# One tile loop for a routed expert layer: fixed experts in the first tiles, earlier zeroing of the token lists, two more tiles routed by VectorE

### Which function is being tuned?

```python
x = x + tanh(g_xattn) * xattn(layernorm(x), ctx)
h = layernorm(x)
scores = sqrt(softplus(h @ router_w.T))            # [2048, 32]
_, idx = top_k(scores + expert_bias, 4)
p = take(scores, idx); p = p / (p.sum(-1) + 1e-20)
def swiglu(h, wg, wu, wd):                         # inner width 128
    g, u = clip(h @ wg.T, -7, 7), clip(h @ wu.T, -7, 7)
    return silu(g) * u @ wd.T
out = sum over the token's 4 experts of p_e * swiglu(h, expert e) + swiglu(h, shared expert)
x = x + tanh(g_ffn) * out
```

### What was edited?

The six early tiles and the rest become one loop of 111 tiles; its first 12 steps carry 16 routing slots each, and the tables of tiles are worked out step by step in the later ones. The shared tiles and the first tile of each expert (`FIXED` = 48 tiles) have experts known beforehand, so their loads and weights need no names. In these the gate and up weights stand in TensorE and the tokens move, so that the hidden layer comes out turned; its transpose and copy go. The first 128 rows of each region are zeroed in the attention, with two regions in one transfer, and every scatter waits for that. An expert's last tile starts 128 rows ahead of its count (not below 0), and the table of places is corrected by three VectorE operations. Tiles 13 and 14 are routed on VectorE, as tile 15 was. The final adds go over two tiles in turn; there are four result buffers and five load buffers in place of three and four.

```diff
-        SCATTERS = [[121 + (6 if tiles[-1] < LAST - 1 else 2) * n for n in range(len(tiles) * K)] for tiles in GROUPS]
+        SCATTERS = [[121 + (2 if g >= FIRST_OWN else 4 if g == FIRST_OWN - 1 else 6) * n for n in range(len(tiles) * K)] for g, tiles in enumerate(GROUPS)]
...
-            def turn_hidden(j):
-                pe.wait_ge(t_hid, j + 1)
-                pe.wait_ge(t_hcopy, j if j < EARLY else j - 1)
-                nc.tensor.transpose(hidden_bank(j)[:, 0:P], hid[:, j % R, :], ident[:]).then_inc(t_hturn, 1)
-
-            def gate_up(j):
-                pe.wait_ge(t_clip, j if j < EARLY else j - 1)
-                pe.wait_ge(t_copy, j + 1)
-                for c in range(C):
-                    w = W[:, bass.ds(expert_of[j], 1), c * 2 * I:(c + 1) * 2 * I].rearrange("p o f -> p (o f)")
-                    ins = nc.tensor.matmul(gate_up_bank(j)[:, 0:2 * I], xgT[:, j % NXT, c, :], w, start=(c == 0), stop=(c == C - 1))
-                ins.then_inc(t_gu, 1)
-
             def name_expert(j):
                 kind, g = TILES[j]
-                if kind == "shared":
-                    pe.wait_ge(expert_in[0], 16)
-                    expert_of[j] = 0
+                if j < FIXED:
+                    for n in range(2):
+                        pe.wait_ge(expert_in[n], 16 * ((E + 2 - n) // 2) if kind == "expert" else 16)
                 else:
-                    pe.wait_ge(expert_in[0], 16 * ((E + 2) // 2))
-                    pe.wait_ge(expert_in[1], 16 * ((E + 1) // 2))
                     pe.wait_ge(expert_out, 1)
+                    pe.wait_ge(keys_raw, len(GROUPS))
                     expert_of[j] = nc.tensor.value_load(expert_i[0:1, g:g + 1], min_val=1, max_val=E)
 
+            def weights_of(j, start, stop):
+                if j < FIXED:
+                    kind, g = TILES[j]
+                    return W[:, g + 1 if kind == "expert" else 0, start:stop]
+                return W[:, bass.ds(expert_of[j], 1), start:stop].rearrange("p o f -> p (o f)")
+
+            def gate_up(j):
+                pe.wait_ge(t_clip, j - 1)
+                pe.wait_ge(t_copy, j + 1)
+                if j < FIXED:
+                    for half in range(2):
+                        for c in range(C):
+                            start = (2 * c + half) * I
+                            ins = nc.tensor.matmul(gate_up_bank(j)[:, half * P:(half + 1) * P], weights_of(j, start, start + I),
+                                                   xgT[:, j % NXT, c, :], start=(c == 0), stop=(c == C - 1))
+                else:
+                    for c in range(C):
+                        ins = nc.tensor.matmul(gate_up_bank(j)[:, 0:2 * I], xgT[:, j % NXT, c, :],
+                                               weights_of(j, c * 2 * I, (c + 1) * 2 * I), start=(c == 0), stop=(c == C - 1))
+                ins.then_inc(t_gu, 1)
+
+            def turn_hidden(j):
+                if j >= FIXED:
+                    pe.wait_ge(t_hid, j + 1)
+                    pe.wait_ge(t_hcopy, turned_until(j - 1))
+                    nc.tensor.transpose(bank(4 + j % 2)[:, 0:P], hid[:, j % R, :], ident[:]).then_inc(t_hturn, 1)
+
...
             def down(j):
-                kind, g = TILES[j]
-                pe.wait_ge(t_hcopy, j + 1)
+                pe.wait_ge(t_hid, j + 1)
+                pe.wait_ge(t_hcopy, turned_until(j + 1))
                 pe.wait_ge(t_out, tiles_until(j - 1, "expert"))
                 pe.wait_ge(t_shared, tiles_until(j - 1, "shared"))
-                w = W[:, bass.ds(expert_of.pop(j), 1), 2 * C * I:FE].rearrange("p o f -> p (o f)")
-                nc.tensor.matmul(bank(6 + j % 2)[:, 0:D], hidT[:, j % R, :], w, start=True, stop=True).then_inc(t_down, 1)
-
-            def tiles(start, stop, beside):
-                for i in range(start, stop + LAGS - 1):
-                    for lag, part in ((0, turn_rows), (5, turn_hidden), (2, gate_up), (1, name_expert), (6, down)):
-                        if start <= i - lag < stop:
-                            part(i - lag)
-                    beside()
-
-            def slots():
-                for _ in range(12):
-                    slot()
-
-            tiles(0, EARLY, slots)
-            pe.wait_ge(t_clip, EARLY)
+                turned_rows = hid[:, j % R, :] if j < FIXED else hidT[:, j % R, :]
+                nc.tensor.matmul(bank(6 + j % 2)[:, 0:D], turned_rows, weights_of(j, 2 * C * I, FE),
+                                 start=True, stop=True).then_inc(t_down, 1)
+                expert_of.pop(j, None)
+
+            tables = tensor_tables()
+            for i in range(len(TILES) + LAGS - 1):
+                for lag, part in ((0, turn_rows), (5, turn_hidden), (2, gate_up), (1, name_expert), (6, down)):
+                    if 0 <= i - lag < len(TILES):
+                        part(i - lag)
+                if i < ROUTE_STEPS:
+                    for _ in range(ROUTE_SLOTS):
+                        slot()
+                else:
+                    next(tables, None)
...
-            n, own = len(tiles), g == len(GROUPS) - 1
+            n, own = len(tiles), g >= FIRST_OWN
...
+            nc.vector.tensor_scalar(last_start, count, float(P), 0.0, ALU.subtract, ALU.max)
...
+            vstep(nc.vector.scalar_tensor_tensor(out=named, in0=region0[:], scalar=s1[:, 0:1], in1=last_start,
+                                                 op0=ALU.is_equal, op1=ALU.mult))
...
+            nc.vector.scalar_tensor_tensor(out=row_i, in0=expert_i, scalar=float(REGION), in1=post_bank[0:1, P:2 * P],
+                                           op0=ALU.mult, op1=ALU.add).then_inc(expert_out, 1)
+            yield from vector_places()
...
+            vstep(nc.vector.tensor_scalar(edge, ntile, float(P), -float(P), ALU.mult, ALU.add))
+            vstep(nc.vector.tensor_tensor(delta, edge, last_start, ALU.subtract))
...
+            vstep(nc.vector.tensor_tensor(behind, rank_of, edge.unsqueeze(1).broadcast_to([P, NT, E]), ALU.is_ge))
+            yield
+            vstep(nc.vector.tensor_tensor(behind, behind, delta.unsqueeze(1).broadcast_to([P, NT, E]), ALU.mult))
+            yield
+            vstep(nc.vector.tensor_tensor(row_of, row_of, behind, ALU.add))
+            yield
...
-                dve.wait_ge(t_hturn, j + 1)
-                dve.wait_ge(t_down, j - R + 1)
-                nc.vector.tensor_copy(hidT[:, j % R, :], hidden_bank(j)[:, 0:P]).then_inc(t_hcopy, 1)
+                if j >= FIXED:
+                    dve.wait_ge(t_hturn, turned_until(j + 1))
+                    dve.wait_ge(t_down, j - R + 1)
+                    nc.vector.tensor_copy(hidT[:, j % R, :], bank(4 + j % 2)[:, 0:P]).then_inc(t_hcopy, 1)
...
-            def add_rows(t):
-
-                dve.wait_ge(yg_in[t], 16 * K)
-                dve.wait_ge(t_shared, t + 1)
+            added = [0]
+
+            def add_rows(tiles):
+
                 for k in range(K):
-                    m = t * K + k
-                    dve.wait_ge(row_added, m)
-                    nc.vector.scalar_tensor_tensor(out=x_sb[:, t, :], in0=yg[m], scalar=share[:, t, k:k + 1],
-                                                   in1=x_sb[:, t, :], op0=ALU.mult, op1=ALU.add).then_inc(row_added, 1)
-
-            def tiles(start, stop, beside):
-                for i in range(start, stop + LAGS - 1):
-                    for lag, part in ((5, hidden_copy), (2, clip), (3, hidden), (6, shared_add)):
-                        if start <= i - lag < stop:
-                            part(i - lag)
-                    beside(i)
-
-            def slots(i):
-                for _ in range(12):
-                    slot()
-
-            tiles(0, EARLY, slots)
-            vector_find_tiles()
-            places = vector_places()
+                    for t in tiles:
+                        dve.wait_ge(yg_in[t if t < SURE else SURE + (t - SURE) // 2], 16 * K * len(tiles))
+                        dve.wait_ge(t_shared, t + 1)
+                        dve.wait_ge(row_added, added[0] - len(tiles) + 1)
+                        nc.vector.scalar_tensor_tensor(out=x_sb[:, t, :], in0=yg[t * K + k], scalar=share[:, t, k:k + 1],
+                                                       in1=x_sb[:, t, :], op0=ALU.mult, op1=ALU.add).then_inc(row_added, 1)
+                        added[0] += 1
+
 
 
             sure_at = {NT + min(E * (t + 1) + 14, NTILE) + LAGS - 1: t for t in range(SURE)}
-
-            def beside(i):
-                next(places, None)
+            tables = vector_find_tiles()
+            for i in range(len(TILES) + LAGS - 1):
+                for lag, part in ((5, hidden_copy), (2, clip), (3, hidden), (6, shared_add)):
+                    if 0 <= i - lag < len(TILES):
+                        part(i - lag)
+                if i < ROUTE_STEPS:
+                    for _ in range(ROUTE_SLOTS):
+                        slot()
+                else:
+                    next(tables, None)
                 if i in sure_at:
```

(121 more changed lines are left out.)

### Where does the old version spend its time?

One profiled execution on the slowest core, in us unless ns is written; L12 is line 12 of the kernel. 1 busy time (PEld: TensorE's weight loads), 2 busy tenths in 40 slices (PEclk: granted clock), 3 DMA queues, 4 the chain that ended last, 5 costly groups with the idle time before them and its releaser, 6 DMA issues.

```text
span 1197.0 us, 25967 instructions
## 1 busy us (share of the span) xinstructions
PE 956.6 (80%) x8591; PEld 571.9 (48%) x8720; DVE 980.5 (82%) x2153; ACT 777.1 (65%) x1443; POOL 614.2 (51%) x995
## 2 busy tenths in 40 slices
PE   5747898898898788888898798877964638999890
PEld 3313454454454444444454454444543426778770
DVE  6769899999998799888999799897953749767578
ACT  1336888888888788778888687786961113445450
POOL 5633445455445865756547766777575400022644
PEclk9958899999999899899999899999996869999995
DMA  5715797898987789989899797977884333456764
GB/s 177 125 34 99 134 160 148 153 175 148 175 155 144 140 141 184 189 157 177 146 181 162 121 153 136 177 151 136 141 161 189 110 107 97 138 174 193 224 195 150
DMA packets 501295, 181.21 MB, mean 151 GB/s; under 512 B 458536, under 2 KB 491560, under 8 KB 501163
## 3 DMA queue, kind: packets, MB, share of 16 engines
q1 hardware_dynamic: 493384, 160.37, 68.2%
q0 software_dynamic: 6144, 16.79, 5.0%
q10 hardware_dynamic: 1634, 2.39, 0.6%
HBM read 39.10 MB, written 27.13 MB: 55 GB/s over the span
## 4 chain that ended last, share of the span: by engine, by line
DVE 36%; PE 27%; POOL 12%; issue 11%; DMA 6%; ACT 4%; SPq 3%; POOLq 0%; DVEq 0%; ACTq 0%
DVE hmax L835 24%; PE banks L504 11%; PE banks L657 6%; DMA pT<-words 4%; PE banks L677 3%; ACT words L1244 3%; POOL pU L1414 2%; DVE x_sb L1144 2%; PE banks L644 2%; DMA pT<-x_rows 2%; POOL x_rows L1504 2%; SPq L1606 1%; PE banks L465 1%; DVE sq L734 1%; POOL w L1460 1%
## 5 line engine op out<-in xcount | busy, mean ns | idle before, releaser
L1244 ACT ACTIVATE words<-banks,nbias,sq 128x1024 uint8<-128x1024 f32 x512 | 615.8, 1206 | 145.9 <-PE banks L504 118.8
L835 DVE TENSOR_REDUCE hmax<-banks 128x1 f32<-128x512 f32 x1024 | 654.2, 683 | 57.2 <-PE banks L504 47.7
L504 PE MATMUL banks<-arena,qT 128*128 128x512 bf16 x1919 | 548.0, 394 | 117.7 <-DVE hmax L835 73.9
L504 PEld LDWEIGHTS banks<-arena,qT 128*128 128x128 bf16 x2048 | 165.9, 99 | 341.7 <-DVE hmax L835 231.4
L1414 POOL CAST pU<-pT 128x1024 bf16<-128x1024 uint8 x256 | 265.4, 1039 | 76.1 <-DMA pT<-words 34.8
L1407 POOL TENSOR_TENSOR nb_t<-umax,sq 128x2 f32<-128x2 f32 x128 | 25.4, 198 | 226.7 <-DVE umax L840 211.1
L657 PE MATMUL banks<-arena,pT 128*128 (+1 forms) x444 | 119.2, 392 | 0.0
L528 PE MATMUL banks<-arena,pT 128*128 128x16 bf16 x2048 | 115.1, 170 | 2.7 <-DMA pT<-words 2.6
L528 PEld LDWEIGHTS banks<-arena,pT 128*128 128x128 f16 x2048 | 107.2, 96 | 13.9 <-issue 6.3
L538 PEld LDWEIGHTS banks<-arena,pU 128*128 128x128 bf16 x2048 | 89.6, 97 | 41.2 <-issue 4.7
L530 PE MATMUL banks<-v_corr,minus_offset 128*128 128x16 f16 x1024 | 101.1, 169 | 0.0
(11 more groups left out here) (278 smaller groups left out, 1028.3 us busy)
## 6 DMA issues: line engine op xcount, KB each, us to landing
arena<-in_experts SPq DMA_DIRECT2D x33, 384.0 KB, 4.4
pT<-x_rows SPq DMA_DIRECT2D x95, 128.0 KB, 2.1
y_rows<-pU SPq DMA_DIRECT2D x95, 128.0 KB
pT<-words SPq DMA_TRANSPOSE x256, 3.8
x_rows<-zero_rows SPq DMA_DIRECT2D x32, 128.0 KB, 1.7
xn<-in_ctxT ACTq DMA_DIRECT2D x4, 512.0 KB, 7.1
out_y<-x_sb SPq DMA_DIRECT2D x16, 128.0 KB, 2.3
x_sb<-in_x SPq DMA_DIRECT2D x1, 1920.0 KB, 14.5
```

The lines of the kernel that those rows point to most:

```text
L504: return nc.tensor.matmul(out, qT[:, t % QR, h, :], kT[:, h // 2, k0:k0 + 512], start=True, stop=True)
L835: nc.vector.tensor_reduce(hmax[:, u % MR, m:m + 1], bank(j % 2), AX.X, ALU.max).then_inc(max_out, 1)
L1244: nc.scalar.activation(out, banks[:, b0:b0 + 2, :].rearrange("p m (n o) -> p (m n) o", o=1), ACT.Exp, bias=nbias[:, u % MR:u % MR + 1], sc ...
```

### What were the times without the change?

| view | value |
|---|---|
| time, median of 3 | 1193.74 us |
| profiled execution: time, span | 1198.29 us, 1197.0 us |
| busy: PE, VectorE, ScalarE, GpSimd | 956.6, 980.5, 777.1, 614.2 us |
| 960 to 980 us: PE busy, granted clock | 3.19 us of 20, 0.64 |
| 1040 to 1060 us: PE busy, granted clock | 20.00 us of 20, 1.00 |
| 1170 to 1197 us: PE busy, VectorE busy | 0.00 and 22.56 us of 27 |

### Faster or slower?

New time over old: 0.9653, so faster.

The kernel takes 1153.38 us (median, 1150.72 to 1156.19) against 1194.45 us before in the same measurement: a ratio of 0.9653, 95% interval 0.9621 to 0.9686, or 41 us. The profiled execution took 1155.14 us with a span of 1153.1 us.

The account below looks back on a forecast made before the run. Bound first by a wait on SyncE's zeroing, then by TensorE at about 1.6 us a tile, with 30 us of VectorE adds behind. Gains of 38, 9, 3 and 2 us less 1 sum to 51: 1143 us, between 1127 and 1161.

Parts of the forecast that it names:

- the zeroing left the path: Between sixth early tile and first listed tile: SyncE's 32 serial zeroings leave the path while the loop runs on, 38 us gained.
- Routing of tiles 13 and 14: Early routing: on VectorE, tile 15's norm no longer waits 7.0 us for GpSimd; 9 us gained despite about 35 more operations.
- The fixed tiles: Tile loop: hidden transpose and copy go, but eight weight loads and VectorE's tables may slow it; 3 us gained.
- The zero transfers in the attention: Attention, DMA engines some 90% busy: zero transfers, and scatters due before the first listed load, cost 1 us.
- The final adds: Tail: two tiles in turn hide the gap between adds, 0.52 us each against 0.486 busy; 2 us gained over 56 adds.
- The other way to end slower: Attention held 3 us at 16 places, fixed tiles at 2 us, gathers ending behind adds: about 1200 us; slower's chance 0.03.

### Why was the prediction right in the sum and wrong in the tail?

The forecast was 1143 us, with a gain of 51 us; the time is 1153.38 us, with a gain of 41 us, inside the range of 1127 to 1161 us.

**The main cause: the zeroing left the path.** The prediction counted 38 us for 32 zero transfers that ran one after the other on SyncE, 1.1 us each, while nearly no tile ran. In the traces the stretch between the sixth tile's down projection and the next fell from 45.7 to 3.0 us. With such transfers put back ahead of the first listed load, and all else of the change kept, the kernel took 1189.68 us, 36.3 us more than with them in the attention. So this term carries 36 of the 41 us, and the tables of names, which were made in the same stretch, were not what filled it: at most some 6 us of the 42.7 are left for them (an estimate). Most of the cost is SyncE's own: in that run it handles the 32 transfers in 34.54 us, and the last lands 1.7 us after it is issued; in the old kernel the DMA engines were 34% busy meanwhile (960 to 980 us).

**Routing of tiles 13 and 14.** The prediction counted 9 us, because tile 15's norm had waited 7.0 us for GpSimd. That wait is 1.1 us now, and the twelve routing steps end 5.3 us earlier. With these two tiles on GpSimd again the kernel took 1160.67 us, 7.3 us more. In the trace of that run the routing steps end 5.1 us later and the tail is 1.4 us longer. The term had the right cause and was 2 to 4 us too large. VectorE's extra operations did not eat it up.

**The fixed tiles.** 3 us were counted, against the fear of eight weight loads a tile; the 105 tiles got 5.4 us faster. Fixed tiles follow one another every 1.55 us, named ones every 1.63 us (937.13 to 938.68 us, and 1044.06 to 1045.69 us, in the chain after). Over the 42 fixed tiles of this stage the difference in pace makes 3.4 us (an estimate); how much of the 5.4 us is the turned form and how much the loads and tables was not taken apart by a run.

**The zero transfers in the attention.** 1 us was counted against them. From 200 to 300 us the DMA share went from 0.92 to 1.01, and the last unpacking of the attention began at 896.39 us, against 896.69 before: no cost can be seen. A cost of a few microseconds could not be seen either, since that start lies anywhere from 889.29 to 896.39 us in the five profiled executions with these transfers in the attention.

**The final adds: the step that failed.** The prediction said that taking two tiles in turn would hide the gap between adds and gain 2 us. The adds did get faster, from one every 0.52 us to one every 0.395 us, and the tail became longer, from 32.5 to 42.0 us. A gap was what GpSimd needed: while the adds ran back to back, one gather of GpSimd stood for 9.20 us, until 0.82 us after the last add of the run, with 16 gathers of 1.25 us each still behind it, and VectorE waited 16.9 us for rows. With a wait put back between adds, and nothing else changed, the longest late gather took 1.17 us and the kernel 1143.0 us, 10.4 us less than as it stands. Not all of that is the adds': the attention had ended 4.9 us earlier in the execution that was traced, and the time from the first final add to the end fell by 7.0 us, from 41.7 to 34.6. The faster adds alone, put into the old kernel, made it slower by as much, 1200.77 against 1193.58 us, with a gather of 12.36 us. This term is the largest error of the sum: it was counted as 2 us gained and was about 7 us lost. Without that loss the kernel would be at some 1146 us (an estimate), 3 us above the forecast.

That the second operand from SBUF is needed for a gather to stand was shown by adds at the same pace that took one operand from PSUM: all gathers beside them took 0.95 us, and the kernel 1140.14 us (the gathered rows of 14 tiles are left out of that sum). The Trainium skill, page SBUF — State Buffer, section "Who interferes with whom", says this: "A DVE instruction with two SBUF inputs contends with a GpSimd instruction that reads SBUF, not with one that only writes it". The gather reads its row numbers from SBUF, and these traces agree: 9.20 us beside adds with two SBUF inputs, 0.95 us beside adds with one. Why a gather stands until the whole run of adds has ended, and not for one add, no run here shows.

**The other way to end slower.** The prediction saw a way to about 1200 us in which the zero transfers hold the attention up at 16 places by 3 us, the 48 fixed tiles take 2 us in place of 1.6, and the gathers, started later, end behind the adds. (The first two alone, 48 and 19 us on top of 1143, make 1210.) The first two did not come. The gathers did end behind them, VectorE waiting 16.9 us for rows. They also opened later: the last group of 28 gathers began 15.6 us before the end of the last down projection in the old kernel (1148.86 and 1164.45 us) and 9.6 us before it in the new one (1101.52 and 1111.10 us). The notice that a result has landed is given three loop steps later than before, which at 1.63 us a step is 4.9 us. That is the small part of the loss: with the gathers opening as late but gaps between the adds, VectorE waited 1.93 us, and the tail was 2.4 us longer than before in place of 9.5 (34.6 against 32.2 us from the first final add to the end).

**Where the sum was lucky.** The other terms come near what was counted for them, 53.4 us in the traces against 49, partly because their errors cancel: the stretch of the zeroing gave 42.7 us where 38 were counted and the tiles 5.4 where 3 were; the routing gave 5.3 where 9 were, and the 1 us against the attention cannot be seen.

### What carries over to other kernels?

Before making a chain of VectorE instructions denser, look at what GpSimd does beside it: in these kernels, where adds with two SBUF operands followed one another without a gap, a gather that was about to start stood until the run ended, and if gathers feed that chain, slower adds are the faster kernel. An instruction with a duration many times that of its neighbours, whose end follows the end of another engine's run by a constant (here by 0.82 or 0.83 us in four kernels), is the line to look for. And small transfers that one queue issues in a row, here at run-time addresses, can cost its handling of each (1.1 us, 32 times) rather than their bytes: take them off the path that everything waits for. This change also made their addresses known and halved their number; what those two were worth by themselves no run shows. Last, four executions of one and the same kernel spread over 6 us here (1142.14 to 1148.26 us), so read a small difference from the stage that the edit touches, and not from the whole time alone.

### What did the runs show of the hardware that I had not expected?

- A gather of GpSimd stood for 9.20, 10.39, 12.36 and 12.36 us in four kernels whose adds ran back to back with two operands from SBUF, and never over 2 us in the same late group where the adds had gaps of some 0.04 us or took one operand from PSUM. It did not begin with the first add: in all four kernels two or three gathers of 0.94 to 1.22 us began and went through beside the run before the next one stood.
- Adds of 128 x 256 that do not wait for the one right ahead of them start every 0.395 us and are shown as 0.48 us long, so they overlap; the same adds with such a wait start every 0.52 us.
- A GpSimd gather of 128 rows costs 1.25 us of that engine (0.95 us and 0.30 us of issue), so the last 28 take 35 us however fast the adds are. With fast adds that no longer disturbed them, VectorE still waited 6.21 us for the last rows.
